# Recurrent units in steps between source tiles, maxima in the routers' loops, a mean from the sums of the copies, the token's row added inside the last experts

## The edit

- The units are cut into 15 steps each. `program.tensor(pe, q - AHEAD)` follows PE's part q of the block, for q from 5 to 19, and `program.vector(dve, j - 1)` follows DVE's maximum of part 5 + j. They run in blocks 2 and 3 instead of at the heads of 3 and 4. The second unit's inputs are loaded ahead of part 8 of block 3 instead of part 14.
- The layers without units load weights and rows ahead of their fifth part (dense) or third load (half layers) instead of ahead of the first. In the second layer DVE's wait for them stands behind the search for rare rows.
- Routers: in the loop over tile c, DVE finds the maxima of tile c - 1 and the places of tile c - 2. POOL adds the row to x for all tiles.
- The last experts add the gathered token's row to each result; the gather of tile c waits for the output of tile c - 8 instead of its transpose. POOL's add of that row in `close_out` is gone.
- The pooled mean: each copy is two multiplications by ones (one per half of the features) that also write their sum; a last small reduction adds the 25 sums. POOL's add of beta waits until the chosen weights are scaled.

```diff
@@ dense_layer, SP
-        for held, at in loads:
-            sp.dma_start(held, at).then_inc(s["in"], 16)
         if aside:
+            for held, at in loads:
+                sp.dma_start(held, at).then_inc(s["in"], 16)
             aside[0][1].sync(sp)
         for i, (b, q, lo, n) in enumerate(parts):
-            if aside and (b, q) == (aside[0][0], ring + 2):
+            if i == DEEP and not aside:
+                for held, at in loads:
+                    sp.dma_start(held, at).then_inc(s["in"], 16)
+            if aside and (b, q) == (aside[1][0], 2 * DEEP):
                 aside[1][1].sync(sp)
@@ dense_layer, PE, after the matmuls of a part
             mm.then_inc(s["used"], 1)
+            for at, program in aside:
+                if at == b and AHEAD <= q < AHEAD + program.steps:
+                    program.tensor(pe, q - AHEAD)
@@ dense_layer, DVE
-            for i in mine[AHEAD:]:
+            for j, i in enumerate(mine[AHEAD:]):
                 peak(i)
+                for at, program in aside:
+                    if at == b and 0 < j <= program.steps:
+                        program.vector(dve, j - 1)
@@ half_layer, SP
         for i, (b, g) in enumerate(parts):
+            if i == 2:
+                for held, at in loads:
+                    sp.dma_start(held, at).then_inc(s["in"], 16)
@@ gru_layer: tensor(pe, j) and vector(dve, j) do one step; the last one
+    program.steps = last + KD + 3
@@ route
-    for c in range(0, TILES, 2):
+    for c in range(TILES):
         pool.wait_ge(prepared, c + 1)
         nc.gpsimd.tensor_tensor(k.x[:, c, :], k.x[:, c, :], residual(c), ALU.add)
...
-                    if c % 2 and add is not None:
-                        add_odd(nc, k, dve, c, s["prepared"], add)
+                def peak(c):
+                    dve.wait_ge(s["biased"], c + 1)
+                    nc.vector.max(best[:, c, :], logits[:, c, :]).then_inc(s["peaked"], 1)
+                def find(c):
+                    dve.wait_ge(s["peaked"], c + 1)
+                    nc.vector.max_index(which[:, c, :], best[:, c, :], logits[:, c, :]).then_inc(s["found"], 1)
...
                         ahead(c + 1)
+                    if c >= 1:
+                        peak(c - 1)
+                    if c >= 2:
+                        find(c - 2)
                     dve.wait_ge(s["scored"], c + 1)
@@ run_experts
-                            pool.wait_ge(s["turned"], c - ROUND + 1)
+                            pool.wait_ge(s["turned"] if last is None else s["out"], c - ROUND + 1)
...
+                    if last is not None:
+                        ins = nc.vector.tensor_tensor(to, to, xin[:, u, :], ALU.add)
                     ins.then_inc(s["out"], 1)
@@ close_out
-                for t in tiles(j):
-                    pool.wait_ge(weighed, t + 1)
-                    nc.gpsimd.tensor_tensor(rows[:, 1, t, :], rows[:, 1, t, :], k.y[:, t, :], ALU.add).then_inc(joined, 1)
...
-                    dve.wait_ge(joined, t + 1)
+                    dve.wait_ge(weighed, t + 1)
@@ pooled_ffn
-                pool.wait_ge(s["prepared"], TILES)
+                pool.wait_ge(s["scaled"], 1)
...
+                    for b in range(KD):
+                        got = turn_psum[:, c % 2, b * P:b * P + n]
+                        ins = nc.vector.scalar_tensor_tensor(yt[:, b, c * P:c * P + n], got, 1.0, k.ones[:, 0:n], ALU.mult, ALU.mult,
+                                                             accum_out=part_sums[:, b, c:c + 1])
...
-                link(nc.vector.tensor_reduce(mean[:], yt[:, :, 0:N], AX_X, ALU.add))
+                link(nc.vector.tensor_reduce(mean[:], part_sums[:], AX_X, ALU.add))
@@ build
-              aside=[(3 + n, (f"gru{n}", ...
+              aside=[(2 + n, (f"gru{n}", ...
```

More of the change, by code:

```diff
@@ L935, in _ @@
             ln_stats(nc, k, dve, link, norm_src, done=s["stats"], counted=counted)
+        if peel is not None:
+            rare_rows_dve(nc, k, dve, link, peel)
         if loads:
             dve.wait_ge(s["in"], given)
[L938 to L939 removed]
         def take(t):
@@ L1400, in sync, with tensor @@
         sp.dma_start(b[:, 1, :], spread(bhh)).then_inc(got, 16)
[L1402 to L1406, removed]
+    last = len(turns)
+    def tensor(pe, j):
+        if j == 0:
+            pe.wait_ge(got, 80)
+            if before is not None:
+                pe.wait_ge(before.read, KD)
+        if j < last:
             if j >= 2:
                 pe.wait_ge(copied, j - 1)
-            for i, part in enumerate(parts):
+            for i, part in enumerate(turns[j][0]):
                 mm = nc.tensor.transpose(tp[:, j % 2, i * P:(i + 1) * P], part, k.ident[:])
             mm.then_inc(turned, 1)
-        pe.wait_ge(copied, len(turns))
-        for rb in range(KD):
+        elif j < last + KD:
+            rb = j - last
+            if rb == 0:
+                pe.wait_ge(copied, last)
             if rb:
@@ L1425, in tensor, with vector @@
             mm.then_inc(mul, 1)
[L1427 to L1430, removed]
+    def vector(dve, j):
+        if j == 0:
+            dve.wait_ge(got, 80)
+            program.link = Chain(dve, linked)
+            program.link(nc.vector.tensor_tensor(b[:, 0, 0:2 * D], b[:, 0, 0:2 * D], b[:, 1, 0:2 * D], ALU.add))
+        link = program.link
+        if j < last:
+            parts, o = turns[j]
             dve.wait_ge(turned, j + 1)
             nc.vector.tensor_copy(o, tp[:, j % 2, 0:len(parts) * P]).then_inc(copied, 1)
-        link(nc.vector.tensor_tensor(b[:, 0, 0:2 * D], b[:, 0, 0:2 * D], b[:, 1, 0:2 * D], ALU.add))
-        for rb in range(KD):
+            return
+        if j < last + KD:
+            rb = j - last
             dve.wait_ge(mul, rb + 1)
@@ L1442, in vector @@
             dve.wait_ge(read, rb + 1)
-        nc.vector.tensor_copy(weight, t[:]).then_inc(act_done, 1)
+            return
+        if j == last + KD:
+            nc.vector.tensor_copy(weight, t[:]).then_inc(act_done, 1)
+            return
+        if j == last + KD + 2:
+            dve.wait_ge(act_done, 5)
+            link(nc.vector.tensor_scalar(t[:], z[:], -1.0, 1.0, ALU.mult, ALU.add))
+            link(nc.vector.tensor_tensor(n[:], n[:], t[:], ALU.mult))
+            link(nc.vector.tensor_tensor(z[:], z[:], h[:], ALU.mult))
+            nc.vector.tensor_tensor(weight, n[:], z[:], ALU.add).then_inc(finished, 1)
+            dve.wait_ge(finished, 1)
+            return
         dve.wait_ge(act_done, 3)
@@ L1568, in _ @@
                     pool.wait_ge(s["in"], 16 * n_in)
-                    add_even(nc, k, pool, s["prepared"], add)
+                    add_rows(nc, k, pool, s["prepared"], add)
             @block.tensor
@@ L1629, in _ @@
                             .then_inc(s["biased"], 1)
-                dve.wait_ge(s["biased"], TILES)
-                for c in range(TILES):
-                    ins = nc.vector.max(best[:, c, :], logits[:, c, :])
-                link(ins)
-                for c in range(TILES):
-                    ins = nc.vector.max_index(which[:, c, :], best[:, c, :], logits[:, c, :])
-                link(ins)
+                peak(TILES - 1)
+                for c in range(TILES - 2, TILES):
+                    find(c)
+                dve.wait_ge(s["found"], TILES)
                 link(nc.vector.tensor_copy(k.key[:, :].rearrange("p (t c) -> p t c", c=K), which[:, :, 0:K]))
```

41 lines of the change are left out of this document (14 added, 27 removed).

## What the kernel has to compute

```python
x = x + L0_gnn(layernorm(x))    # two graph convolutions with edge weights, elu
x = x + L0_ffn(layernorm(x))    # 8 experts, top 2, softmax over all
x = x + L1_gnn(layernorm(x))    # two convolutions; their weights come out of two GRU steps
x = x + L1_ffn(layernorm(x))    # 32 experts, top 1
x = x + L2_gnn(layernorm(x))    # one convolution
x = x + L2_ffn(layernorm(x))    # 8 experts, the router sees the mean of all tokens
x = x + L3_gnn(layernorm(x))    # reverse graph, two weights
x = x + L3_ffn(layernorm(x))    # 16 experts, top 2, then layer norm
# in L1_gnn:  W = gru_step(iw, iw, wih, whh, bih, bhh)      W: 256 x 256
def gru_step(x, h, wih, whh, bih, bhh):
    gi = x @ wih.T + bih; gh = h @ whh.T + bhh
    r, z = sigmoid(ir + hr), sigmoid(iz + hz); n = tanh(inn + r * hn)
    return (1.0 - z) * n + z * h
# in L2_ffn:  logits = mean(x, axis=1) @ Wr + br
# in L3_ffn:  y = x + sum_k topk_w[k] * expert_k(x);  out = layer_norm(y) * gamma + beta
```

## Baseline

| what | value |
|---|---|
| median of 3 runs | 3463.88 us (3460.83 to 3468.28) |
| profiled execution | 3463.94 us |
| span of its profile | 3462.2 us, 46104 instructions |
| PE / PEld busy | 2713.9 us (78%) / 1693.4 us (49%) |
| DVE / ACT / POOL busy | 1455.3 us (42%) / 947.4 us (27%) / 1731.7 us (50%) |
| mean granted clock of PE | 0.828 |

### Profiler output for the unedited kernel

One profiled execution on the slowest core, in us unless ns is written; L12 is line 12 of the kernel. 1 busy time (PEld: TensorE's weight loads), 2 busy tenths in 40 slices (PEclk: granted clock), 3 DMA queues, 4 the chain that ended last, 5 costly groups with the idle time before them and its releaser, 6 DMA issues. The chain is left out here.

```text
span 3462.2 us, 46104 instructions
## 1 busy us (share of the span) xinstructions
PE 2713.9 (78%) x14664; PEld 1693.4 (49%) x14665; DVE 1455.3 (42%) x4861; ACT 947.4 (27%) x2267; POOL 1731.7 (50%) x1272
## 2 busy tenths in 40 slices
PE   3344468988999858499899949599799799958991
PEld 1122233467444647354454635354389455557991
DVE  8899943344544553532410243520324200061216
ACT  6899910000343412411100101210134200022223
POOL 5888878780784127787288026486100300014545
PEclk6555579999999769799999855599799899958995
DMA  9989887767999436644244135544000444319994
GB/s 322 293 286 286 286 268 213 203 160 222 380 352 345 142 116 205 200 86 84 75 80 86 47 113 140 157 83 86 10 28 0 146 125 127 86 40 316 339 338 131
DMA packets 458510, 606.07 MB, mean 175 GB/s; under 512 B 168607, under 2 KB 360737, under 8 KB 448340
## 3 DMA queue, kind: packets, MB, share of 16 engines
q1 hardware_dynamic: 302228, 532.67, 44.8%
q0 software_dynamic: 130896, 50.61, 12.3%
q10 hardware_dynamic: 25200, 20.49, 1.8%
HBM read 423.29 MB, written 180.32 MB: 174 GB/s over the span
## 5 line engine op out<-in xcount | busy, mean ns | idle before, releaser
L599 POOL DMA_INDIRECT table_t<-sums,index_from x392 | 635.6, 1621 | 227.9 <-issue 118.5
L599 POOL DMA_INDIRECT table_pairs<-sums,index_to x392 | 607.8, 1550 | 163.5 <-issue 120.2
L1234 PE MATMUL sum_psum<-abuf,pieces 128*128 128x512 f16 (+1 forms) x3150 | 615.3, 354 | 5.4 <-DVE pieces L1279 5.4
L920 PE MATMUL sum_psum<-abuf,y 128*128 128x512 f32 (+3 forms) x1800 | 567.1, 474 | 55.6 <-DMA abuf<-table_pairs 34.4
L920 PEld LDWEIGHTS sum_psum<-abuf,y 128*128 128x128 f32 x1800 | 299.1, 191 | 313.6 <-issue 245.0
L1234 PEld LDWEIGHTS sum_psum<-abuf,pieces 128*128 128x128 bf16 x3150 | 277.8, 98 | 312.5 <-DVE pieces L1279 6.3
L1774 POOL DMA_INDIRECT m_x_xin<-tokens,gather_i x178 | 173.4, 974 | 278.8 <-POOLq L1536 225.5
L920 PE MATMUL sum_psum<-abuf,acc 128*128 128x512 f32 (+1 forms) x700 | 292.7, 581 | 9.6 <-DMA abuf<-table_pairs 9.6
L1780 POOL DMA_INDIRECT results<-m_x_yo,land_i x178 | 174.6, 981 | 207.7 <-DVE m_x_yo L1895 138.2
L1844 PE MATMUL m_x_hp<-m_x_xt,m_x_wa 128*128 128x128 f32 (+1 forms) x1720 | 256.7, 301 | 24.2 <-DMA m_x_wb<-in_L_ffn_w_dram 7.2
L1830 PE MATMUL m_x_yp<-m_x_wb,m_x_h 128*128 128x256 f32 (+2 forms) x860 | 253.4, 428 | 15.3 <-ACT m_x_h L1873 11.5
(11 more groups left out here) (424 smaller groups left out, 3502.9 us busy)
## 6 DMA issues: line engine op xcount, KB each, us to landing
abuf<-table_pairs SPq DMA_DIRECT2D x250, 512.0 KB, 8.9
table_pairs<-zero SPq DMA_DIRECT2D x50, 1600.0 KB, 5.7
abuf<-table_counts SPq DMA_DIRECT2D x90, 640.0 KB, 4.5
table_t<-zero SPq DMA_DIRECT2D x25, 1600.0 KB
abuf<-table_t SPq DMA_DIRECT2D x150, 256.0 KB, 2.6
m_x_wa<-in_L_ffn_w_dram SPq DMA_DIRECT2D x65, 512.0 KB, 4.8
m_x_wb<-in_L_ffn_w_dram SPq DMA_DIRECT2D x65, 512.0 KB, 6.4
abuf<-table_pairs SPq DMA_DIRECT2D x150, 128.0 KB, 3.0
```

What stands on the lines that cost most here:

```text
L599: nc.gpsimd.indirect_dma_start(table[:, :], bass.IndirectOffsetOnAxis(ap=index[:, g, j:j + 1], axis=0), k.sums[:, g, j, 0:width], None, co ...
L920: mm = nc.tensor.matmul(k.sum_psum[:, b % 2, f, lo:lo + n], h[:, c, f * P:(f + 1) * P], operand(i % ring, c - q * QUART, n), start=(c == 0 ...
L1234: mm = nc.tensor.matmul(k.sum_psum[:, b % 2, f, 0:n], pieces[:, v, c, f * P:(f + 1) * P], k.abuf[:, i % RING_HALF, c - g * AHEAD, 0:n], st ...
```

## Timing with the edit

| what | before | changed |
|---|---|---|
| median | 3463.74 us (3460.83 to 3468.28) | 3413.78 us (3408.82 to 3419.66) |
| profiled execution | 3463.94 us | 3415.46 us |
| span of its profile | 3462.2 us | 3413.7 us |
| mean granted clock of PE | 0.828 | 0.832 |

What follows compares the result with a forecast made beforehand. No single engine bounds the whole: blocks stand in a row with barriers, each priced separately. The terms -9.6 - 3.6 - 3.0 - 15.1 - 5.9 + 0.5 - 10.5 sum to -47.2, so 3463.9 becomes 3416.7 us; range 3404 to 3438.

Steps and rivals of the forecast that it cites:

- Units: First layer: recurrent units in steps between parts of blocks 2 and 3 save 9.6 us, ends 3 and 12.
- Its own work is 16.5: First layer: of the 21.4 us the second unit holds PE, 4.9 are idle and 16.5 us are work.
- Loads behind the first parts: PE starts earlier: second layer by 3.6 us (ends 1 and 4), last layer by 3.0 us (ends 1.5 and 3).
- Routers: Three routers: maxima and searches fill DVE's gaps in the loop, saving 15.1 us together, ends 10 and 17.
- Pooled mean: Pooled block: sums beside the copies replace the 6.67 us reduction and 2.46 us scaling, saving 5.9 us, ends 3 and 8.
- The rule on two SBUF inputs: After the pooled block: tile 0's bias-row add would be held until POOL's moved add ends; sum unchanged.
- Last experts: Last expert stage: one 0.42 us add per tile, hidden except in the last; cost 0.5 us, ends 0 and 3.
- Rival (b): Last expert stage becomes bound by the ring of gathers; from 0.73 us per tile the whole gain is eaten; 5%.
- Close: Close of the kernel: POOL's 25 adds leave the chain, DVE becomes the bound; saves 10.5 us, ends 5 and 14.
- Rival (a): Thinner covers: units still stall PE, router tiles lengthen, ACT's order holds the close; 27 us gained, 3437 us; 14%.
- Rival (c): Pooled block: reading sums back lengthens the loop by 0.3 us per tile, gain there 0; 3422.6 us, inside the 77%.
- (d): Middle expert stage: PE's clock, at half level all through, changes level with the new times; 2%.

Runs made afterwards that it cites:

- experiment 1: Changed kernel with both recurrent units one column block earlier (blocks 1 and 2): 3401.5 us, ratio 0.9823.
- experiment 2: Changed kernel with the second unit's inputs loaded ahead of part 14 of block 3 again, instead of part 8: 3424.5 us, ratio 0.9886.
- second profiles: One more profile of each kernel, unedited: the changed kernel again at 3413.1 us, the kernel before again at 3464.3 us.
- Experiment 7: Changed kernel with weights and rows loaded ahead of the first part again in the second and last dense layers: 3416.3 us, ratio 0.9861.
- Experiment 6: Changed kernel with the routers' maxima and searches behind the loop again, POOL still adding the row for all tiles: 3430.5 us, ratio 0.9897.
- experiment 8: Changed kernel with odd tiles' row added by DVE again in the first and third routers, maxima still in the loop: 3412.9 us, ratio 0.9839.
- experiment 11: The changed kernel once more, without an edit: 3413.1 us, ratio 0.9846.
- experiment 3: Changed kernel with POOL's add of beta released by the last normalized tile again, instead of by the scaled weights: 3421.6 us, ratio 0.988.
- experiments 5 and 9: Changed kernel with, in the close, POOL adding two of five tiles per group except the last: 3410.7 us; or DVE working without POOL: 3413.9 us.

## Review

### Why the prediction was right, and where not

**Units.** The mechanism was right: block 3 at the scatter's time, the wait of 4.71 us gone, SP's new wait free. The size was not: 13.1 to 13.6 us where I had 9.6 and gave 12 as the end. The term that failed is "Its own work is 16.5". PE's busy time in the earlier trace rows holds slow matmuls: behind the unit's wait of 1.96 us for the gates the granted clock was 0.66 in the stretch 715 to 720, and the eight products took 3.19 and 2.41 us. In steps they take 1.98 and 1.88 at full clock (above), and the unit costs PE 13.5 us in all (block 3 takes 64.9 us with it and 51.4 without it, in experiment 1). So the wait had a second price, in the clock behind it, which I had written down as work: 1.7 of the 3.0 us. The other 1.3 are the ends of groups: a row of six transposes that DVE's answer follows took 0.87 us, and in steps of four and two between parts the next work starts 0.65 us after them. The stall for the loads was 0.48 us and not 1.2 with 0.4 for late answers. That the loads had to move is shown by experiment 2, and that the first unit was hidden by the scatter by experiment 1.

**Loads behind the first parts.** 4.2 (3.6 between the second profiles) and 2.9 us for 3.6 and 3.0. Experiment 7 brings both waits back at the starts and shows that the first reaches the end of its layer; it doesn't settle the total.

**Routers.** 16.2 for 15.1, at the unchanged pace that I took. The 0.7 us at the end were as worked out. What went was larger: from the last logits to the cast it had been 5.55, 5.99 and 6.84 us with 8, 16 and 32 experts, where I took 5.35, 5.8 and 6.4 (and my three gains add up to 15.2, not 15.1). Experiment 6 takes 15.4 of it back. Of the part that I had reasoned through with POOL, experiment 8 shows that it plays no role.

**Pooled mean.** 7.5 to 8.3 for 5.9. The loop grew by 1.2 us and not by 2.8: the pair of multiplies takes 0.49 us and not 0.62: one takes 0.29 us, where my nearest row, 0.347, was of another form (bf16 written, three inputs named). Which part of the form makes the difference, no run shows. The tail was 0.47 us as forecast. The remaining 0.7 of 8.3 is when the weights landed: PE's wait for them was 6.70 us before and 5.96 here, and 6.95 in experiment 11, so that part is not the change's doing.

**The rule on two SBUF inputs.** The bias row's add to tile 0 did meet POOL's moved add:

```profile
2488.92 13.74 POOL L2180 TENSOR_TENSOR x<-x,pool_edge 128x6400 f32<-128x6400 f32 x1 [110.35 <-DVE pool_b2b L2289]
...
2496.09 0.42 DVE L2294 TENSOR_TENSOR y<-y,pool_yp 128x256 f32<-128x256 f32 x1 [7.26 <-PE pool_yp L2213]
2496.54 6.41 DVE L2296 TENSOR_TENSOR y<-y,pool_b2b 128x256 f32<-128x256 f32 x1
```

It was held until POOL ended, at 2502.66, while the add just before it, with one operand from PE's results, was not. The loop from PE's restart to the last layer took 198.0 us instead of 197.8, and 197.6 in experiment 3, where POOL's add was over before it: the hold costs 0.4 us at most, and the sum had it at nothing. By the Trainium skill, SBUF — State Buffer, section "Who interferes with whom", that is the rule for two SBUF inputs. The same section says that a scaling from SBUF can use a mode that wants the shared pair of ports, and a reduction can't: experiment 3 agrees on both, 7.71 us held against 0.20 not. In the last experts the new add of the token's row, with two SBUF inputs, took 424 to 426 ns in all 65 tiles. That says little of the rule, since only one of the 65 overlaps an indirect DMA of POOL, which starts its scatter when the add is done; that one took 426 ns. The better rows are those of the second layer: 16 of its 25 overlap an indirect DMA, and none took over 484 ns in the kernel before, where the DMA's own row is 1.00 us or longer.

**Last experts.** The profile seemed to put 4.5 us of cost where I had 0.5 and ended the range at 3. With three profiles of the old code (304.6 us on the mean) and eleven of the new one (305.0) nothing of that is left that can be measured; the profiles of the result had caught the old code at its quickest. Three profiles that spread over 5.2 us don't exclude a cost of some 3 us either. The 0.5 us that I had forecast stand behind the last bias sum, in the table's last row. Since this row is chance, the closeness of the sum is luck in part: the other rows give 54.1 us (53.2 between the second profiles) where 47.7 were forecast, and this row hid 4.5 of the excess. Rival (b) needed 0.73 us per tile; no tile got longer.

**Close.** 9.4 for 10.5, DVE the bound, with one gap, of 2.21 us ahead of the third group, where I had 2.2. A group takes 9.96 us for 10.0, but the parts that I named (3.65, 1.2, 0.9, 3.87) add up to 9.6: the opening takes 1.46 us, since its last instruction runs beside POOL. The start gained 0.6 us and not 1.0, for DVE came 10.5 us after the last bias sum where it had been 11.1. What I had too low is the third group, 10.68 us from its first join to the next group's: that join stood beside POOL's first scalings and took 1.59 us for two, not 0.87. The tail behind the last group, 7.2 us, was as forecast (7.3). The slow adds that I had only carried over from the earlier trace rows are themselves contention, as experiments 5 and 9 show.

Rival (a) is excluded by the same numbers: PE waited once in the units, for 0.48 us, the router's tile kept its 1.161 us, and ACT held the close for the 2.21 us forecast. Rival (c) is excluded by the 1.2 us of the loop, (d) by the middle expert stage, which took 173 us in both kernels, at a granted clock of 0.50. Two more slips of the sums: all high ends together give 58 us, that is 3405.9, so the range's 3404 lies below them; and the fourth group of the close was counted with 9.7 us. Neither matters for the result.

### What to carry to other kernels

Work that waits for answers is cheap to hide between the parts of a long stream, if its inputs are loaded as early as its first step stands; put it where the stream waits for something else anyway. A wait of PE can cost more than its length, through the slow clock behind it (here 1.7 us behind a wait of 1.96), so take the price of a block from its rows at full clock. Before giving DVE's work to POOL, look whether both read SBUF at the same time: here POOL's help cost DVE most of what it took off (1.2 of 1.7 us), and DVE alone was quicker (8.96 us per group instead of 9.96). A sum that comes out can hide terms that don't: compare stretch by stretch, and take a second profile of each kernel before a difference in one stretch is given a cause.

### What the runs showed of the hardware that I had not expected

- A scaling of two numbers per partition stood for 7.71 us behind POOL's add, and ended 0.02 us behind it. So a small size doesn't protect an instruction on the chain that PE waits for: PE's start moved by 7.5 us.
- Ten adds and products of 128x256 with both operands in SBUF took DVE 3.5 us with POOL idle; five of them took 3.87 us with POOL at the same kind of work.
- A multiply of 128x128 with its sum took 0.29 us, the reading of the sum 0.08 us, and a pair of both 0.49 us.
- The same expert stage, 65 tiles of 3.73 us with about 1 MB of weights each, took 301.6 to 306.8 us with the old code and 302.4 to 307.1 with the new: a single profile of it can't show a cost of 4 us.
